# Other banks and another buffer for the last FFN unit of each stage

**Trace summary.** How to read it: one execution, slowest core, us unless ns; L and a number is a source line. 1 busy time by engine, 2 the same in 40 slices (tenths; PEclk the granted TensorE clock), 3 DMA queues, 4 the chain that set the end, 5 groups by cost and what they waited for, 6 DMA issues and landing times.

```text
span 1905.4 us, 44411 instructions
## 1 busy us (share of the span) xinstructions
PE 1613.6 (85%) x13288; PEld 1216.4 (64%) x13288; DVE 1331.5 (70%) x3549; ACT 1128.1 (59%) x2795; POOL 1057.0 (55%) x1709
## 2 busy tenths in 40 slices
PE   4464999999458899999999999999998839999995
PEld 4464899999344455555555555555554438999994
DVE  6764788888527567677777677777767346888885
ACT  2341678767235666666666666666665515666663
POOL 5775577777523344444554445544453334777775
PEclk9999999999768999999999999999999859999997
DMA  6233122221077755557655566455661021222210
GB/s 203 93 118 108 42 63 63 62 62 50 30 122 112 123 95 91 108 99 127 108 98 108 100 127 107 99 108 100 115 107 42 29 99 45 64 63 65 60 54 20
DMA packets 147647, 166.11 MB, mean 87 GB/s; under 512 B 16310, under 2 KB 138204, under 8 KB 147422
## 3 DMA queue, kind: packets, MB, share of 16 engines
q1 hardware_dynamic: 133774, 128.37, 33.9%
q0 software_dynamic: 12864, 34.10, 5.7%
q10 hardware_dynamic: 784, 0.81, 0.1%
HBM read 100.75 MB, written 63.25 MB: 86 GB/s over the span
## 4 chain that ended last, share of the span: by engine, by line
PE 66%; DVE 9%; issue 7%; ACT 6%; POOL 6%; DMA 3%; SPq 1%; DVEq 0%; POOLq 0%; ACTq 0%
PE bank L1386 25%; PE bank L1546 9%; PE bank L1530 6%; PE bank L1510 5%; PE bank L1574 5%; ACT space L908 4%; PE bank L1471 3%; DVE bm L1285 3%; PE bank L1393 2%; PE bank L1378 2%; PE bank L1512 2%; POOL sorted L607 2%; PE bank L1486 2%; PE bank L1459 2%; PE bank L1473 2%
## 5 line engine op out<-in xcount | busy, mean ns | idle before, releaser
L1285 DVE TENSOR_REDUCE bm<-bank 128x4 f32<-128x512 f32 x640 | 435.1, 686 | 241.7 <-PE bank L1512 238.1
L908 ACT ACTIVATE space<-bank 128x512 f32<-128x512 f32 x640 | 370.2, 595 | 310.0 <-PE bank L1546 197.0
L745 POOL TENSOR_SCALAR_AFFINE_SELECT space<-space 128x256 f32<-128x256 f32 x512 | 200.6, 409 | 443.3 <-ACT space L908 442.6
L850 ACT ACTIVATE space<-bank 128x256 bf16<-128x256 f32 x560 | 209.8, 380 | 202.4 <-PE bank L1459 118.9
L1510 PE MATMUL bank<-ks,qsa 96*128 96x512 bf16 (+3 forms) x1024 | 279.0, 312 | 45.3 <-DVE bm L1285 27.9
L1530 PE MATMUL bank<-qsa,ks 99*128 99x512 bf16 (+3 forms) x1024 | 249.2, 305 | 55.4 <-ACT space L908 50.3
L1386 PE MATMUL bank<-w_h,xtO_l 128*128 x1120 | 247.2, 305 | 8.2 <-DVE xtO_l L1266 8.2
L1510 PEld LDWEIGHTS bank<-ks,qsa 96*128 96x128 bf16 x1024 | 101.2, 99 | 199.9 <-DVE bm L1285 121.6
L1386 PEld LDWEIGHTS bank<-w_h,xtO_l 128*128 128x128 f32 x1120 | 199.0, 196 | 10.1 <-issue 9.9
L1512 PE MATMUL bank<-mask_q,identb 128*128 128x128 bf16 x1024 | 197.0, 224 | 0.0
L1546 PE MATMUL bank<-space,va 128*17 128x512 f32 (+3 forms) x2048 | 183.2, 454 | 1.4 <-POOL space L745 1.4
(11 more groups left out here) (259 smaller groups left out, 4426.6 us busy)
## 6 DMA issues: line engine op xcount, KB each, us to landing
scratch<-chunks SPq DMA_DIRECT2D x64, 384.0 KB, 2.5
qsa<-scratch SPq DMA_DIRECT2D x192, 128.0 KB, 4.5
ks<-scratch SPq DMA_DIRECT2D x192, 128.0 KB, 7.8
qsa<-sorted SPq DMA_DIRECT2D x108, 132.0 KB, 2.1
x<-out_dram SPq DMA_DIRECT2D x16, 512.0 KB, 4.8
res<-out_dram SPq DMA_DIRECT2D x16, 512.0 KB, 10.1
chunks<-sorted SPq DMA_DIRECT2D x32, 132.0 KB, 2.1
x<-in_L_attn_x_dram SPq DMA_DIRECT2D x6, 512.0 KB, 4.2
```

Of the source, the lines that this page charges most:

```text
L745: ins = eng.affine_select(out=v, in_=v, compare_op=ALU.is_ge, fill=0.0, base=0, pattern=[[0, 2], [1, P]], channel_multiplier=-1)
L850: ins = eng.activation(junk[:, (4 if done == "z" else 0) + 2 * b + m, :], halves(src(b))[:, m, :], ACT.Square, accum_out=dst[:, 2 * b + m: ...
L908: eng.activation(dst, v, ACT.Exp, scale=SCALE).then_inc(sem["exp_ready"], 1)
L1285: eng.tensor_reduce(dst, src, AX.X, ALU.max).then_inc(sem["block_maxima"], 1)
```

**Timings so far.**

- median of 3 runs: 1906.41 us (1906.34 to 1907.4)
- the profiled execution: 1907.31 us, span 1905.4 us
- TensorE (PE) busy: 1613.6 us, 85%
- VectorE (DVE) busy: 1331.5 us, 70%
- ScalarE (ACT) busy: 1128.1 us, 59%
- GpSimd (POOL) busy: 1057.0 us, 55%
- chain that ended last, by engine: PE 66%, DVE 9%, issue 7%, ACT 6%, POOL 6%, DMA 3%

**Reference program.**

```python
x = x + 0.5 * ffn(layernorm(x))
x = x + attention(layernorm(x))      # 16 heads, causal
x = x + 0.5 * ffn(layernorm(x))
# ffn: top 2 of 4 experts by a gate; for each chosen expert
#   h = relu(layernorm(x @ w1 + b1) * g1 + be1)
#   y = layernorm(h @ w2 + b2) * g2 + be2
# weighted by a softmax of the two gate scores, summed, plus the FFN's input
```

**Patch.** The final unit of each stage (`final(n)`) writes its second product into banks 0 and 1 and takes its low half from `xt["O"][1]`, the buffer that holds the transposed inputs of the units. VectorE makes that low half one step earlier, behind the sum of unit NU - 3 and in front of the shifts of unit NU - 2. TensorE waits for `y_normed` of the final unit in place of `z_scaled` of the unit before. All other units are as they were.

```diff
+        def hlow(n):
+            return xt["O"][1] if n in (NU - 1, 2 * NU - 1) else hl
...
-        zbank = bank[:, 5:7, :]
+        def final(n):
+            return n in (NU - 1, 2 * NU - 1)
+        def zbank(n):
+            return bank[:, 0:2, :] if final(n) else bank[:, 5:7, :]
...
 (VectorE)
+            def hidden_low(m):
+                if final(m):
+                    eng.wait_ge(sem["y_ready"], at("y_ready", m))
+                else:
+                    eng.wait_ge(sem["z_ready"], at("z_ready", m - 1))
+                for c in range(C):
+                    eng.wait_ge(sem["h_high"], at("h_high", m, c + 1))
+                    eng.scalar_tensor_tensor(out=hlow(m)[:, c, :], in0=tps[:, c, :], scalar=0.0,
+                                             in1=hh[m % 2][:, c, :].bitcast(fp32), op0=ALU.max,
+                                             op1=ALU.subtract).then_inc(sem["h_low"], 1)
             def ffn(k, s):
                 n = FIRST[k] + s
-                if 0 <= s - 2 < NU:
-                    m = n - 2
-                    eng.wait_ge(sem["z_ready"], at("z_ready", m - 1))
-                    for c in range(C):
-                        ...
+                if 0 <= s - 2 < NU - 1:
+                    hidden_low(n - 2)
...
                     eng.tensor_tensor(acc[m % NACC], acc[m % NACC], v[:, :, 0, :], ALU.add).then_inc(sem["sum_first"], 1)
+                if s == NU:
+                    hidden_low(n - 1)
...
 (TensorE)
                     for b in range(2):
-                        eng.wait_ge(sem["z_scaled"], at("z_scaled", m - 1, b + 1))
+                        if final(m):
+                            eng.wait_ge(sem["y_normed"], at("y_normed", m))
+                        else:
+                            eng.wait_ge(sem["z_scaled"], at("z_scaled", m - 1, b + 1))
                         for j in range(2):
                             e = held[m][b][j]
-                            v = halves(zbank[:, b, :])[:, j, :]
-                            products(v, lambda a, c: (hh[m % 2], hl)[a][:, c, (2 * b + j) * P:(2 * b + j + 1) * P],
+                            v = halves(zbank(m)[:, b, :])[:, j, :]
+                            products(v, lambda a, c: (hh[m % 2], hlow(m))[a][:, c, (2 * b + j) * P:(2 * b + j + 1) * P],
```

More of the change, by code:

```diff
@@ L874, in ffn @@
                     eng.wait_ge(sem["z_var"], at("z_var", m - 2))
-                    squares(lambda b: zbank[:, b, :], ss2[m % 2], "z", m)
+                    squares(lambda b: zbank(m)[:, b, :], ss2[m % 2], "z", m)
             def turn_high(n):
@@ L1222, in ffn @@
                             ins = eng.scalar_tensor_tensor(
-                                out=u[m % 2][:, 2 * b + j:2 * b + j + 1, :], in0=halves(zbank[:, b, :])[:, j:j + 1, :],
+                                out=u[m % 2][:, 2 * b + j:2 * b + j + 1, :], in0=halves(zbank(m)[:, b, :])[:, j:j + 1, :],
                                 scalar=zf[m % 2][:, 2 * b + j:2 * b + j + 1], in1=g2b[:, bass.ds(held[m][b][j], 1), :],
```

**Outcome.** The edit hardly moved the run time (-0.33%).

The changed kernel took 1898.7 us, median of 18 runs (1894.54 to 1907.39), beside 1905.99 us for the kernel before, median of 18 (1901.29 to 1913.99). The ratio is 0.9967, 95% interval 0.9955 to 0.9979: 6.3 us less, somewhere between 4.0 and 8.6 us (the plain medians differ by 7.3 us). The profiled execution took 1898.21 us.

What follows compares the result with a forecast made beforehand. No engine is full at each FFN stage's end; a chain of waits sets the time. Two tails of about 3.0 us, together about 6.1, take 1906.4 to 1900.3 us; expected 1900.4, 1898.6 to 1903.4 in 8 of 10 cases.

Steps and rivals of the forecast that it cites:

- its 3.8 us of idle ahead of the final product: End of the second FFN stage: TensorE goes on at once at about 1880.3 instead of 1884.13, so 3.8 us go.
- the low half's new buffer: Final unit's input: both low halves, 1.29 us together, are there by about 1877.4, so TensorE need not wait for them.
- not all 3.8 us would be kept: GpSimd, second stage: its unmoved addition ends at 1887.06, so the variance starts at about 1887.1 to 1887.2; 3.0 us saved.
- 6.07 us from its start to the variance's data: Final product, second stage: GpSimd needs its squares 6.07 us after its start, which would now be 1886.4.
- the attention passes stage A's gain on: Behind the first stage: the attention's first load waits for the last stores, so those 3.0 us pass on as well.
- The feared way to a slower end: Attention: earlier start shifts its engines, losing some 0.7 us in each of 16 sequences, about 1911 us; slower 0.03 overall.
- get in each other's way in the tail: Tail of each stage: VectorE and GpSimd hinder each other, losing 1 us per stage; called more likely than the slower end.
- the 6.1 of the sum: Both stage tails together: about 6.1 us less, from 1906.4 to 1900.3 us, 0.32%.

**Why the prediction was right, and where a size was off.**

The main cause of the faster kernel: the final unit of a stage no longer waits with its second product until VectorE has scaled the unit before and freed its two PSUM banks. The gain is read from GpSimd's power, which makes a reciprocal root of a unit's variance: from the power for the unit before to that for the final unit, 3.01 us went in stage B (8.93 to 5.92 us) and 3.02 us in stage A (8.94 to 5.92 us). Two tails make 6.0 us, and the time fell by 6.3 us (ratio 0.9967, interval 0.9955 to 0.9979). With the banks alone, and the low half left in its old place, the distances were 5.92 us as well and the ratio 0.996; with the new buffer alone they were 8.78 and 8.87 us and the ratio 1.0006.

Point by point:

- That TensorE would lose its 3.8 us of idle ahead of the final product: so it was. The product now starts at 1873.90, on the heels of the last matmul of the unit before at 1873.86. The forecast had the low half's new buffer as a part of the way there; the buffer turned out to bring nothing, as the kernel with the banks alone kept the whole gain.
- That not all 3.8 us would be kept, because GpSimd, in program order, first adds up the unit before: so it was, to the tenth. The forecast was that the variance starts 1.3 to 1.4 us behind the start of that addition; it starts 1.36 us behind it (1879.61 to 1880.97). The kernel with the banks alone shows that this is a limit: there TensorE started the product after 1.46 us of idle, and nothing was lost. That GpSimd's order is the limit rests on its rows, as no run moved its work.
- That the product would need 6.07 us from its start to the variance's data, as it had: this size was off. It needed 4.45 us from its start to the end of the squares (1873.90 to 1878.35), where the old one had needed 5.98 us (1884.13 to 1890.11). The forecast held the old product's pace, and most of that product ran at TensorE's lower clock: the matmuls alone took 5.10 us before and 3.57 us after. It changed nothing in the sum, since GpSimd ends later than either figure (its addition ended at 1880.89). It only made the slack in front of GpSimd larger than forecast: 2.5 us instead of 0.6 to 0.7.
- That the attention passes stage A's gain on: the runs fit this. From the first power to its first load the time fell from 18.78 to 15.77 us. With stage A alone changed, the ratio was 0.9985 (0.9966 to 1.0004), which by itself does not tell the gain from nothing. But the whole change took at least 4.0 us off, more than the 3.0 us of stage B's tail, so at least a part of stage A's gain reaches the end. The feared way to a slower end, that the attention loses 11 us by its other start, did not come: the kernel is faster. The stretch behind the load took 1366.4 us on average with the shorter tail and 1365.6 us without it, and scatters by 8 us, so a shift of 2 us either way would not show.
- That VectorE and GpSimd could get in each other's way in the tail and cost 1 us in each stage: no such cost. VectorE's shifts, which add the experts' offsets, took 2.94 us beside GpSimd's work where they had taken 2.95 us, and the power took 1.04 us as before. Only the variance between them took 0.26 us in place of 0.19 us.
- The time came out at 1898.7 us where 1900.4 us was forecast. The tails do not explain the difference of 1.7 us, as they gave 6.0 us against the 6.1 of the sum. Some 0.4 us of it is the kernel before, whose median is 1905.99 us in 18 runs and was 1906.41 us in the three that the forecast started from; the rest is within the scatter of the runs. The interval of the measured gain, 4.0 to 8.6 us, holds the 6.0.

The clock behind the third point, as windows of the two kernels show it: columns are the window, its length, busy time and instructions of PE, PEld, DVE, ACT and POOL, then the granted TensorE clock, the DMA share and GB/s. First the kernel before, from the end of the second-to-last product on:

```profile
1880.30:1884.10 3.80, 0.01 (x1) 0.00 (x0) 2.36 (x5) 1.81 (x6) 2.12 (x4) 1.00 0.00 0
1884.10:1885.40 1.30, 1.26 (x11) 1.26 (x12) 1.20 (x3) 0.00 (x0) 0.99 (x2) 1.00 0.27 98
1885.40:1888.70 3.30, 3.30 (x18) 3.11 (x17) 2.83 (x5) 0.84 (x4) 1.64 (x2) 0.51 0.10 34
```

then the final product of the changed kernel:

```profile
1873.90:1877.40 3.50, 3.50 (x31) 3.21 (x29) 0.55 (x2) 2.59 (x10) 1.59 (x4) 1.00 0.00 0
```

Before, TensorE did nothing for 3.8 us, and the clock fell from 1.00 (2.4 GHz) to 0.51 (about 1.2 GHz) 1.3 us into the product, so that it took from 1884.13 to about 1889.2. After, there is no gap, the clock stays at 1.00, and the product takes from 1873.90 to about 1877.5. The Trainium skill's "TensorE: Matmul & The Clock Gate", Part 1, has the lower clock as the default, which activity lifts. The two traces agree as far as they go: the clock went down behind the gap, if only 1.3 us into the work, and stayed up without one. So the gap that went gave twice here, the gap itself and the pace behind it, and the second gift went into slack.

**What to carry to other kernels.**

At the drain of a pipeline, look which resource the last unit still shares with the one before, and whether something lies idle that the steady state needs and the tail does not: here banks 0 and 1. Before adding up the idle that goes, follow the next engine's program order and see what it has to do first; here its addition for the unit before, which stands ahead of the final variance, capped a gain that could have been some 2.5 us larger in each tail by when the squares were ready. Whether another order on GpSimd would bring that is not shown. Look also at what feeds the work in the way: the two stores ahead of that addition seem to hold it up, but VectorE's sum, which it needs, was done only 0.27 us before it began. Of a change in two parts, run each alone: one of them may be idle ballast, as the buffer was here. And a gain of 0.3% is easier read from a distance between two fixed points of the trace than from the times.

**What the runs showed of the hardware that was not expected.**

- The runs of one kernel scattered more than the first three let one think: the kernel before took 1906.34 to 1907.4 us in three runs and 1895.01 to 1913.82 us in 31, and in the traces of six kernels an untouched stretch took 1362 to 1370 us, which alone is 8 us.
- An idle gap of TensorE did not always bring the clock down, and not at the same point. After 1.46 us of idle, with the banks alone, it was 1.00 in the whole product (500.10 to 503.60). Behind each of the six gaps of 3.8 us in these traces it fell to 0.50 or 0.51: at the first matmul with the buffer alone (0.50 from 500.90 to 503.90 in stage A, and so in B) and at the end of B with stage A alone changed, 0.3 us into the product at the end of A and 1.3 us into it at the end of B in the kernel before, and 0.7 us into it at the end of A with stage B alone changed. Such a difference in when the clock fell and rose again is most of the 0.16 us by which the powers of the kernel with the buffer alone stood closer in A than before: from the product's start to the start of the squares of its second half it took 5.01 us (500.94 to 505.95) where it had taken 5.15 us (499.38 to 504.53).
